# The causal part's first norm moved into the last feed-forward stage's slots, and a shorter lag in the causal input stage

## The chip, the cores and the metric

The kernel runs on 1 core of one Trainium2 chip. The metric is device time in microseconds (us); lower is better. The engines are TensorE (PE; its weight loads PEld), VectorE (DVE), ScalarE (ACT), GpSimd (POOL) and SyncE (SP), which issues the DMAs.

## The reference

x has 16 batches of 512 rows with 128 features, in fp32. Four parts follow one another, each added to x after a norm of its result:

```python
x = L0_attn_x
x = x + _layernorm(_L0_attn_ref(_layernorm(x), filt))          # a long convolution
x = x + _layernorm(_L0_ffn_ref(_layernorm(x), ...))            # 2 layers: local attention, feed-forward
x = x + _layernorm(_L1_attn_ref(_layernorm(x), w_attn, ...))   # causal attention, 16 heads of 8
x = x + _layernorm(_L1_ffn_ref(_layernorm(x), ...))            # a mixture of experts

def _layernorm(x, eps=1e-05):
    return (x - mean) / sqrt(var + eps)

# feed-forward of one layer of _L0_ffn_ref
h = shift_token(x)
h = (h - mu) / sqrt(var + 1e-05) * lg + lb
a, g = split(h @ w1 + b1, 2)
x = x + (a * gelu(g)) @ w2 + b2

# input of _L1_attn_ref
qkv = x @ w_attn + b_attn
```

The change touches two lines of it: the norm of the second part's result and its sum into x, and the norm of that x ahead of `x @ w_attn`.

## The kernel before

All of x stays in SBUF: X is x itself and S the current part's result, both 128 partitions x 64 row tiles x 128 features. A batch is 4 row tiles (TB = 4), and NB = 16. The stages run one after another: convolution, local attention and feed-forward for layer 0, the same for layer 1, causal input, causal attention, experts. A stage is one block with a hand-written instruction list for each engine; all engines meet at its end.

**Feed-forward** (`feed_forward`, lines 812 to 972) runs NB + 2 slots. In slot b VectorE makes statistics of batch b (`ln.stats`), adds the output of batch b - 2 to x_b and writes S (line 949, semaphore `upd`), makes the shift of the norm (line 149, semaphore `shifted`), then the products z of batch b - 1 (line 957) and half of the normed input h_normed of batch b (line 143, semaphore `hb`). GpSimd waits for `upd` of b - 2 and `hb` of b - 1, makes rs = (var + eps) to the power -1/2 (`ln.power`, line 137) and x_b = S + b2 (line 859, read two slots later). ScalarE makes h_t, the other half of h_normed and three GELUs; TensorE transposes, multiplies by w2 (b - 2) and by w1 (b - 1). After layer 1's last slot S holds the whole second part's result.

**Causal input** (in `causal_attention`, lines 1002 to 1231) runs slots s = 0 to 18 on items a = s, b = s - 2 (LAG_B) and c = s - 3 (LAG_Q). Item a: statistics of S (line 1188), rs and shift on GpSimd (lines 1072 and 1075), s_normed = norm of S on ScalarE (line 1136), and the sum into X on GpSimd (line 1084, semaphore `x_ok`). Item b: statistics of X (line 1192), in one set with those of a, so rs and shift are 8 wide; attn_in = norm of X on ScalarE (also line 1136), four transposes (line 1121) and their copy attn_in_t (line 1167). Item c: two q/k projections (line 1108) and v (line 1113) on TensorE. q and k are split in three bf16 parts: the first by ScalarE (line 1154), the rest by VectorE (line 1219), the second by ScalarE for q (line 1162) and GpSimd for k (line 1093), the third by VectorE in the next slot (`third`, line 1176). SP stores the parts to DRAM (line 1046) from two buffers in turn, and ScalarE waits for the store of two batches before. VectorE also writes v into S (line 1223). In slots 0 to 3 GpSimd fills the stacks of the next stage with four memsets (line 1089), each waiting for the shift of slot s + 1; the cast of line 1093 stands behind them.

Of the kernel before, what the change touches and what calls it, by code (L numbers as in the profile page):

```python
# [17 lines left out]
ALU = mybir.AluOpType  # L18
# [42 lines left out]
def program(nc, x, filt, wqkv, qsc, ksc, wo, lng, lnb, w1, b1, w2, b2, wat, bat, wpr, bpr, cenT, ebias,  # L61
# [16 lines left out]
    with ExitStack() as whole:  # L78
# [90 lines left out]
        def load_moe(sp):  # L169

            row = lambda a, n: a.rearrange("(a n) -> a n", a=1).to_broadcast([P, n])
            for name, src in (("wp", wpr), ("bp_", row(bpr, D)), ("cen", cenT), ("eb", row(ebias, NE)), ("wr", wrT),
                              ("ws", wsT)):
                whole_tile = moe[name][tuple(slice(None) for _ in src.shape)]
                sp.dma_start(whole_tile, src).then_inc(moe_in.sem, 16)
        with ExitStack() as layers:
# [66 lines left out]
        experts(nc, sb, ps, steps, env)  # L243

# [566 lines left out]
def feed_forward(nc, L, sb, ps, steps, q, env):  # L811
# [4 lines left out]
    with ExitStack() as ctx:  # L816
# [10 lines left out]
        base = L * NB  # L827

# [4 lines left out]
        with nc.Block() as block:  # L833
# [71 lines left out]
            def _(act):  # L905
                def slot(b, u, has):
# [10 lines left out]
                    if has(1):  # L917
                        act.wait_ge(q["tp"].sem, q["tp"].at(n - 1))
                        if has(2):
                            act.wait_ge(q["a"].sem, q["a"].at(n - 2))  # L920
                        act.activation(HF[:, :], TP[:, :], ACT.Identity, bias=gb[:, 1:2], scale=gb[:, 0:1])\
                            .then_inc(q["ht"].sem, 1)
                        for c, m in enumerate(CH):
# [51 lines left out]
def causal_attention(nc, sb, ps, steps, env):  # L975
# [7 lines left out]
    with ExitStack() as outer:  # L983
# [19 lines left out]
        with ExitStack() as ctx:  # L1003
            w, bqk, bv, w_in = (env[k] for k in ("wat_t", "bqk", "bv", "causal_in"))
            mhalf = env["mhalf"]
            LAG_B, LAG_Q = 2, 3
            wqk = sb("w_qk", [P, 2, D], ctx=ctx)
            bqs = sb("b_qk_scaled", [P, 2], ctx=ctx)
            T = [sb(f"s_normed{u}", [P, TB, D], ctx=ctx) for u in range(2)]
# [4 lines left out]
            st = sb("cin_pieces", [P, 2, TB, 6], ctx=ctx)  # L1014
            mv = [sb(f"cin_mv{u}", [P, 2, TB, 2], ctx=ctx) for u in range(2)]
            ve = [sb(f"cin_var{u}", [P, 2, TB], ctx=ctx) for u in range(2)]
            neg = [sb(f"cin_neg_mean{u}", [P, 2, TB], ctx=ctx) for u in range(2)]
            rs = [sb(f"cin_rs{u}", [P, 2, TB], ctx=ctx) for u in range(2)]
            sh = [sb(f"cin_sh{u}", [P, 2, TB], ctx=ctx) for u in range(2)]
# [4 lines left out]
            t_ok, x_ok, y_ok, tp, yt, vps, vst, bs_ok = (  # L1024
                steps("cin_" + n) for n in ("t_ok", "x_ok", "y_ok", "tp", "yt", "vps", "vst", "bs"))
# [8 lines left out]
            def norms(s):  # L1034
                live = [k for k, n in enumerate(items(s)[:2]) if n is not None]
                return slice(live[0], live[-1] + 1) if live else None

            flat = lambda a, k: a[:, k, :].rearrange("p k t -> p (k t)")
            SLOTS = range(NB + LAG_Q)

            with nc.Block() as block:  # L1041
# [17 lines left out]
                def _(pool):  # L1059

                    fills = [(QS[0], 0.0), (KS[0], TWO_ONES), (QS[1], 0.0), (KS[1], TWO_ONES)]
                    def power(s):
                        u, k = s % 2, norms(s)
                        if k is None:
                            return
                        pool.wait_ge(stats.sem, stats.at(s))
                        if s >= 2:

                            for done, n in zip((t_ok, y_ok), items(s - 2)[:2]):
                                if n is not None:  # L1070
                                    pool.wait_ge(done.sem, done.at(n))
                        pool.tensor_tensor(flat(rs[u], k), flat(ve[u], k), mhalf[:, 0:(k.stop - k.start) * TB],
                                           ALU.pow).then_inc(rstd.sem, 1)
                        pool.wait_ge(rstd.sem, rstd.at(s))
                        pool.tensor_tensor(flat(sh[u], k), flat(rs[u], k), flat(neg[u], k), ALU.mult)\
                            .then_inc(shifted.sem, 1)

                    power(0)
                    for s in SLOTS:
                        a, b, c = items(s)  # L1080
# [15 lines left out]
                def _(pe):  # L1096
                    pe.wait_ge(w_in.sem, 64)
                    pe.wait_ge(bs_ok.sem, 1)
                    for s in SLOTS:
                        a, b, c = items(s)  # L1100
# [24 lines left out]
                def _(act):  # L1125
# [8 lines left out]
                    def normed(u, k, outs, pieces):  # L1134
                        for t in range(TB):
                            last = act.activation(outs[:, t, :], pieces(t), ACT.Identity, bias=sh[u][:, k, t:t + 1],
                                                  scale=rs[u][:, k, t:t + 1])
                        return last

                    for s in SLOTS:  # L1140
                        a, b, c = items(s)
                        u = s % 2
                        if norms(s) is not None:
                            act.wait_ge(shifted.sem, shifted.at(s))
                        if a is not None:
                            if a >= 2:
                                act.wait_ge(x_ok.sem, x_ok.at(a - 2))
                            normed(u, 0, T[u], lambda t: S[:, a * TB + t, :]).then_inc(t_ok.sem, 1)
# [21 lines left out]
                def _(dve):  # L1170
# [8 lines left out]
                    def statistics(s):  # L1179
                        a, b = items(s)[:2]  # L1180
                        u, k = s % 2, norms(s)
                        if k is None:
                            return
                        if s:
                            dve.wait_ge(stats.sem, stats.at(s - 1))
                        if a is not None:
                            for t in range(TB):
                                last = dve.bn_stats(st[:, 0, t, :], S[:, a * TB + t, :])
                        if b is not None:
                            dve.wait_ge(x_ok.sem, x_ok.at(b))  # L1190
                            for t in range(TB):
                                last = dve.bn_stats(st[:, 1, t, :], X[:, b * TB + t, :])
# [4 lines left out]
                        for j in range(k.start, k.stop):  # L1197
                            for t in range(TB):
                                last = dve.bn_aggr(mv[u][:, j, t, :], st[:, j, t, :])
                        last.then_inc(stats.sem, 1)  # L1200
                        dve.wait_ge(stats.sem, stats.at(s, 2))
                        dve.tensor_scalar(neg[u][:, k, :], mv[u][:, k, :, 0], -1.0, None, ALU.mult)
                        dve.tensor_scalar(ve[u][:, k, :], mv[u][:, k, :, 1], EPS, None, ALU.add)\
                            .then_inc(stats.sem, 1)

                    statistics(0)
                    for s in SLOTS:
                        c = items(s)[2]
# [6 lines left out]
                        statistics(s + 1)  # L1215
                        if c is not None:
# [783 lines left out]
```

## Time and profile before

| | us |
|---|---|
| median of 3 runs | 2584.24 (2583.83 to 2590.4) |
| the profiled execution | 2586.5 |
| its span | 2584.8 |
| TensorE busy | 2360.7 (91%) |
| VectorE busy | 2105.9 (81%) |
| ScalarE busy | 1737.9 (67%) |
| GpSimd busy | 1405.4 (54%) |

The span is the time from the first to the last recorded instruction. A row of the timeline merges neighbours of one kind; the idle time before it and what ended it stand in square brackets. A granted clock of 1.00 is 2.4 GHz. A row of the windows view has the stretch, its length, then busy time (and instructions) of PE, PEld, DVE, ACT and POOL, the granted clock, the DMA engines' busy share and GB/s. Loss of time counts only on the engine that sets a stage's pace.

### The profile page before, as it was taken

To read this page: it belongs to the slowest core of one execution; us is meant where nothing else is said; L and a number is where in the kernel's file an instruction comes from. 1 tells how busy PE (TensorE), PEld (TensorE's weight loads), DVE (VectorE), ACT (ScalarE), POOL (GpSimd) and SP (SyncE) were. 2 spreads that over 40 slices of the span, in tenths; PEclk is the share of its full clock that TensorE was granted. 3 is DMA by queue.
4 is the path that set the end of the run, shared out by engine and by line. 5 is a ranking of instruction groups with operands and counts; after the bars stand their busy time and mean duration, and the time that the engine had idled before them with its cause. 6 is when DMAs were issued, how large, how long until landed. Compare 5 with 4: busy or idle time off the path is not lost. (4 is left out here: it accounts for less than half of the span.)

```text
span 2584.8 us, 61124 instructions
## 1 busy us (share of the span) xinstructions
PE 2360.7 (91%) x21440; PEld 1509.4 (58%) x21440; DVE 2105.9 (81%) x5975; ACT 1737.9 (67%) x4218; POOL 1405.4 (54%) x1491
## 2 busy tenths in 40 slices
PE   5599999999898999999989947899999999699996
PEld 2377777776565777777756624455555554444543
DVE  7688888887777888888867778888888885488886
ACT  6778777786445877778764467366666667366664
POOL 6777777775225777777742274233333334255554
PEclk8899999999899999999999978799999999799998
DMA  4011111111011111111110024222222220000000
GB/s 127 22 35 35 31 34 35 35 33 33 15 33 32 35 34 33 35 35 35 35 24 17 11 71 149 69 72 71 67 75 70 68 72 21 1 13 13 13 13 17
DMA packets 81087, 108.04 MB, mean 42 GB/s; under 512 B 31956, under 2 KB 57360, under 8 KB 76048
## 3 DMA queue, kind: packets, MB, share of 16 engines
q1 hardware_dynamic: 79744, 103.61, 15.7%
q8 instruction: 174, 2.85, 0.5%
q14 instruction: 129, 1.06, 0.1%
q10 hardware_dynamic: 1040, 0.52, 0.1%
HBM read 48.27 MB, written 16.78 MB: 25 GB/s over the span
## 5 line engine op out<-in xcount | busy, mean ns | idle before, releaser
L1451 DVE TENSOR_REDUCE maxima<-scores_a 128x1 f32<-128x512 f32 (+3 forms) x1024 | 429.4, 480 | 71.7 <-PE scores_a L1349 71.3
L548 POOL TENSOR_TENSOR rnorm<-sumsq,mhalf 128x16 f32<-128x16 f32 x128 | 372.8, 2912 | 46.1 <-DVE sumsq L788 44.9
L1331 POOL TENSOR_SCALAR_AFFINE_SELECT probs_t<-probs_t 128x384 f32<-128x384 f32 (+1 forms) x512 | 196.8, 409 | 366.1 <-ACT probs_t L1433 366.1
L1431 ACT ACTIVATE probs_t<-scores_b 128x1024 f32<-128x1024 f32 x256 | 262.3, 1025 | 162.9 <-PE scores_b L1397 162.9
L544 POOL TENSOR_TENSOR rot_a<-rot_a,rot_b 128x512 f32<-128x512 f32 x128 | 163.6, 1278 | 239.0 <-DVE rot_b L778 239.0
L1347 PE MATMUL scores_a<-k_stack,q_stack 96*128 96x512 bf16 (+3 forms) x1024 | 239.6, 310 | 8.2 <-PEq L1041 6.5
L540 POOL TENSOR_TENSOR rot_a<-rot_a,rot_b 128x512 f32<-128x512 f32 x128 | 216.6, 1692 | 0.0
L699 ACT ACTIVATE o_t<-o_ps 128x512 f32<-128x512 f32 x128 | 76.4, 597 | 192.1 <-PE o_ps L613 192.1
L1349 PE MATMUL scores_a<-mk 128*128 128x128 bf16 x1024 | 194.4, 225 | 0.0
L1397 PE MATMUL scores_b<-q_stack,k_stack 128*128 128x512 bf16 (+3 forms) x1024 | 183.5, 302 | 5.0 <-ACT probs_t L1431 4.8
L1362 PE MATMUL o_t_quad<-probs_t,values_quad 128*32 128x512 f32 (+3 forms) x2048 | 178.9, 445 | 2.6 <-POOL probs_t L1331 2.6
L1397 PEld LDWEIGHTS scores_b<-q_stack,k_stack 128*128 128x128 bf16 x1024 | 82.2, 98 | 160.4 <-ACT probs_t L1433 89.7
L638 PEld LDWEIGHTS qk_ps<-wo,o_t 128*128 128x128 f32 x1024 | 133.2, 191 | 63.2 <-ACT o_t L699 39.0
L1822 DVE SCALAR_TENSOR_TENSOR acc<-experts,gates,acc 128x128 f32<-128x128 f32 x576 | 160.0, 341 | 11.7 <-PE experts L1647 11.5
L750 DVE TENSOR_REDUCE score_neg_max<-scores_ps 128x8 f32<-128x1024 f32 x128 | 155.3, 1214 | 1.7 <-PE scores_ps L606 1.5
L1647 PE MATMUL experts<-w_routed,u_t 128*128 128x512 f32 x320 | 151.7, 597 | 3.7 <-DVE acc L1822 3.7
L137 POOL TENSOR_TENSOR ffn_ln_rs<-ffn_ln_ve,mhalf 128x4 f32<-128x4 f32 x32 | 32.6, 1019 | 225.2 <-DVE S L949 176.8
L1739 ACT ACTIVATE products<-experts_act,gates 128x128 f32<-128x128 f32 x384 | 109.3, 370 | 61.1 <-PE experts_act L1657 61.1
L718 ACT ACTIVATE probs<-scores_ps,score_neg_max 128x128 f32<-128x128 f32 x512 | 149.2, 403 | 0.1
L929 ACT ACTIVATE gelu<-g_ps,b 128x512 f32<-128x512 f32 (+1 forms) x96 | 65.5, 682 | 122.1 <-PE g_ps L894 122.0
L586 PE MATMUL o_ps<-vx,probs_t 128*64 128x65 f32 x2048 | 146.7, 225 | 0.0
L585 PE MATMUL o_ps<-v,probs_t 128*64 128x65 f32 x2048 | 146.7, 225 | 0.0
(210 smaller groups left out, 6881.0 us busy)
## 6 DMA issues: line engine op xcount, KB each, us to landing
vx<-v SPq DMA_DIRECT2D x256, 130.0 KB, 2.3
q_stack<-qk_split SPq DMA_DIRECT2D x96, 192.0 KB
k_stack<-qk_split SPq DMA_DIRECT2D x96, 192.0 KB
qk_split<-qk_parts SPq DMA_DIRECT2D x16, 768.0 KB, 3.9
out_dram<-out SPq DMA_DIRECT2D x16, 256.0 KB, 2.3
s_shifted<-S SPq DMA_DIRECT2D x32, 127.0 KB
wq<-in_L_ffn_wqkv SPq DMA_DIRECT2D x2, 768.0 KB, 5.5
q_stack<-neg_max_parts SPq DMA_DIRECT2D x96, 8.0 KB, 1.8
```

The lines of the kernel that those rows point to most:

```text
L540: pool.tensor_tensor(A1[:, Q_], A1[:, Q_], A2[:, Q_], ALU.add).then_inc(q["radd"].sem, 1)
L544: pool.tensor_tensor(A1[:, K_], A1[:, K_], A2[:, K_], ALU.add).then_inc(q["radd"].sem, 1)
L548: pool.tensor_tensor(rn[:, :], ss[:, :], mhalf[:, :], ALU.pow).then_inc(q["rn"].sem, 1)
L750: dve.tensor_reduce(mx[:, :], SCH, AX, ALU.max, negate=True).then_inc(q["nmx"].sem, 1)
L1331: pool.affine_select(diag, diag, [[0, n_], [1, P]], ALU.is_ge, 0.0, base=0, channel_multiplier=-1).then_inc(cut.sem, 1)
L1347: pe.matmul(o, q[0:MAXR, hh, i * P:(i + 1) * P], k[0:MAXR, hh, 0:(i + 1) * P], start=True, stop=False, skip_group_check=True)
L1349: last = pe.matmul(o[:, i * P:], mk[:, 5, :], mk[:, 3, :], start=False, stop=True, skip_group_check=True)
L1362: last = pe.matmul(OP[CW * c:CW * (c + 1), j * P:], VS[u][:, j, c, :], PT[u][c][:, OFT[j]:OFT[j] + (TB - j) * P], start=(j == 0), stop=(j ...
L1397: last = pe.matmul(o, k[0:FULL, hh, j * P:(j + 1) * P], q[0:FULL, hh, j * P:], start=True, stop=True)
L1431: act.activation(PT[u][c][:, 0:1024], B[:, 0:1024], ACT.Exp).then_inc(ex.sem, 1)
L1451: last = dve.tensor_reduce(MX[g][:, hh % GH, i:i + 1], A[:, OFF[i]:OFF[i] + (i + 1) * P], AX, ALU.max)
L1822: dve.scalar_tensor_tensor(ACC[n % 2][:, t, :], E[(n * FILLS + f) % len(E)][:, e, :], gt[n % 2][:, t, i:i + 1], base, ALU.mult, ALU.add)\
```

## The change

A class `FirstNorm` holds the buffers, semaphores and the four steps for one batch: statistics of S (VectorE), rs and shift (GpSimd), s_normed (ScalarE), sum into X (GpSimd). In the last layer's feed-forward stage, slot b runs statistics for batch b - 3, rs, shift and s_normed for b - 4, and the sum for b - 5. Its 18 slots get through statistics of batch 14, s_normed of 13 and the sum of 12; the rest goes on in the first slots of the causal input stage (`late + s`, late = 18). On GpSimd of both feed-forward stages `ln.power` now stands ahead of the wait for `upd`, and the new steps ahead of `ln.power`. In the causal input stage item a is gone, the norm of X is item b = s, and the projections are c = s - 1; statistics, rs and shift are 4 wide; ScalarE makes attn_in ahead of the first parts instead of behind them. The memsets also wait for the sum into X of their slot.

```diff
+    def statistics(self, dve, b, updated, base):
+        n = b - 3
+        dve.wait_ge(updated.sem, updated.at(base + n))
...
+        for t in range(TB):
+            last = dve.bn_stats(self.st[:, t, :], self.S[:, n * TB + t, :])
...
+        for t in range(TB):
+            last = dve.bn_aggr(self.mv[u][:, t, :], self.st[:, t, :])
...
+        dve.tensor_scalar(self.neg[u][:, :], self.mv[u][:, :, 0], -1.0, None, ALU.mult)
+        dve.tensor_scalar(self.ve[u][:, :], self.mv[u][:, :, 1], EPS, None, ALU.add).then_inc(self.stats.sem, 1)
...
+    def power(self, pool, b):
+        n = b - 4
...
+        pool.tensor_tensor(self.rs[u][:, :], self.ve[u][:, :], self.mhalf[:, 0:TB], ALU.pow).then_inc(self.rstd.sem, 1)
+        pool.wait_ge(self.rstd.sem, self.rstd.at(n))
+        pool.tensor_tensor(self.sh[u][:, :], self.rs[u][:, :], self.neg[u][:, :], ALU.mult)\
+            .then_inc(self.shifted.sem, 1)
...
+    def normed(self, act, b):
+        n = b - 4
...
+        act.wait_ge(self.shifted.sem, self.shifted.at(n))
+        if n >= 2:
+            act.wait_ge(self.x_ok.sem, self.x_ok.at(n - 2))
+        for t in range(TB):
+            last = act.activation(self.T[u][:, t, :], self.S[:, n * TB + t, :], ACT.Identity,
+                                  bias=self.sh[u][:, t:t + 1], scale=self.rs[u][:, t:t + 1])
+        last.then_inc(self.t_ok.sem, 1)
+
+    def add(self, pool, b):
+        n = b - 5
...
+        pool.wait_ge(self.t_ok.sem, self.t_ok.at(n))
+        xb = self.X[:, n * TB:(n + 1) * TB, :]
+        pool.tensor_tensor(xb, xb, self.T[n % 2][:, :, :], ALU.add).then_inc(self.x_ok.sem, 1)
...
@@ feed_forward, gpsimd
                     if has(0):
+                        if has(1):
+                            pool.wait_ge(q["hb"].sem, q["hb"].at(n - 1))
+                    if first:
+                        first.power(pool, b)
+                        first.add(pool, b)
+                    if has(0):
+                        ln.power(pool, n)
                         if has(2):
                             pool.wait_ge(q["upd"].sem, q["upd"].at(n - 2))
-                        if has(1):
-                            pool.wait_ge(q["hb"].sem, q["hb"].at(n - 1))
-                        ln.power(pool, n)
@@ feed_forward, scalar: behind h_t, ahead of the GELUs
+                    if first:
+                        first.normed(act, b)
@@ feed_forward, vector: behind ln.stats, ahead of the update of S
+                    if first:
+                        first.statistics(dve, b, q["upd"], base)
@@ causal_attention
-            LAG_B, LAG_Q = 2, 3
+            LAG_Q = 1
+            first, updated = env["first_norm"], env["sems_f"]["upd"]
+            x_ok, late = first.x_ok, NB + 2
...
-                return [n if 0 <= n < NB else None for n in (s, s - LAG_B, s - LAG_Q)]
+                return [n if 0 <= n < NB else None for n in (s, s - LAG_Q)]
@@ gpsimd
-                        if a is not None:
-                            pool.wait_ge(t_ok.sem, t_ok.at(a))
-                            xb = X[:, a * TB:(a + 1) * TB, :]
-                            pool.tensor_tensor(xb, xb, T[s % 2][:, :, :], ALU.add).then_inc(x_ok.sem, 1)
                         power(s + 1)
+                        first.power(pool, late + s)
+                        first.add(pool, late + s)
                         if s < 4:
                             stack, value = fills[s]
                             pool.wait_ge(shifted.sem, shifted.at(s + 1))
+                            pool.wait_ge(x_ok.sem, x_ok.at(min(late + s - 5, NB - 1)))
@@ scalar
-                            normed(u, 0, T[u], lambda t: S[:, a * TB + t, :]).then_inc(t_ok.sem, 1)
+                        if b is not None:
+                            act.wait_ge(shifted.sem, shifted.at(b))
+                            if b >= 1:
+                                act.wait_ge(tp.sem, tp.at(b - 1))
+                            for t in range(TB):
+                                last = act.activation(Y[:, t, :], X[:, b * TB + t, :], ACT.Identity,
+                                                      bias=sh[u][:, t:t + 1], scale=rs[u][:, t:t + 1])
+                            last.then_inc(y_ok.sem, 1)
+                        first.normed(act, late + s)
...
-                        if b is not None:
-                            if b >= 1:
-                                act.wait_ge(tp.sem, tp.at(b - 1))
-                            normed(u, 1, Y, lambda t: X[:, b * TB + t, :]).then_inc(y_ok.sem, 1)
@@ vector
                         statistics(s + 1)
+                        first.statistics(dve, late + s, updated, NB)
```

## Rows read from the trace of the kernel before

**Rows 1.** Windows view, the two stages, all engines: us, busy us (x instructions), clock, DMA.
```profile
1341.90:1484.85 142.95, 134.87 (x640) 84.21 (x640) 104.26 (x352) 66.27 (x129) 36.21 (x32) 0.96 0.06 14
1484.85:1620.35 135.50, 75.05 (x256) 42.91 (x256) 99.96 (x372) 89.31 (x196) 76.97 (x73) 0.76 0.36 111
```

**Rows 2.** Windows view, one slot of the last feed-forward stage, same columns.
```profile
1399.00:1407.27 8.27, 8.27 (x43) 5.20 (x41) 6.49 (x23) 4.06 (x8) 2.28 (x2) 1.00 0.07 16
```

**Rows 3.** Timeline, the same slot: start, us, engine, line, out<-in, idle before.
```profile
1401.88 0.69 DVE L949 TENSOR_TENSOR S<-ffn_out,x_b 128x512 f32<-128x512 f32 x1 [0.58 <-PE ffn_out L883]
...
1402.65 1.02 POOL L137 TENSOR_TENSOR ffn_ln_rs<-ffn_ln_ve,mhalf 128x4 f32<-128x4 f32 x1 [6.01 <-DVE S L949]
1402.74 0.69 ACT L929 ACTIVATE gelu<-g_ps,b 128x512 f32<-128x512 f32 x1 [2.76 <-PE g_ps L894]
...
1403.64 1.29 POOL L859 TENSOR_TENSOR x_b<-S,b 128x512 f32<-128x512 f32 x1
1403.70 1.25 DVE L149 SCALAR_TENSOR_TENSOR ffn_ln_sh<-ffn_ln_mv,ffn_ln_rs 128x4 f32<-128x4 f32 x1 [1.13 <-POOL ffn_ln_rs L137]
...
1404.88 0.74 DVE L957 SCALAR_TENSOR_TENSOR z<-a_ps,b,gelu 128x512 f32<-128x512 f32 x1
...
1405.54 0.97 DVE L143 TENSOR_SCALAR h_normed<-S,ffn_ln_mv,ffn_ln_rs 128x64 f32<-128x64 f32 x4
```

**Rows 4.** Timeline, start of the causal input stage, all engines.
```profile
1486.74 0.87 DVE L1188 BATCH_NORM_STATS2 cin_pieces<-S 128x6 f32<-128x128 f32 x4
...
1488.17 1.65 ACT L1136 ACTIVATE s_normed<-S,cin_sh,cin_rs 128x128 f32<-128x128 f32 x4 [2.34 <-POOL cin_sh L1075]
1488.33 0.87 DVE L1188 BATCH_NORM_STATS2 cin_pieces<-S 128x6 f32<-128x128 f32 x4
1489.90 1.26 POOL L1084 TENSOR_TENSOR X<-X,s_normed 128x512 f32<-128x512 f32 x1 [1.82 <-ACT s_normed L1136]
...
1492.47 3.51 POOL L1089 MEMSET q_stack<- 64x4096 f32 x1
1492.77 3.23 DVE L1202 TENSOR_SCALAR cin_neg_mean<-cin_mv 128x8 f32<-128x8 f32 x1
```

**Rows 5.** Timeline of TensorE, causal input stage: q/k projections 0, 4 and 15.
```profile
1504.38 3.40 PE L1108 MATMUL qk_p<-attn_in_t,w_qk 128*128 128x512 f32 x4 [0.69 <-ACT attn_in_t L1167]
...
1537.98 3.67 PE L1108 MATMUL qk_p<-attn_in_t,w_qk 128*128 128x512 f32 x4 [0.69 <-ACT attn_in_t L1167]
...
1609.35 3.50 PE L1108 MATMUL qk_p<-attn_in_t,w_qk 128*128 128x512 f32 x4 [0.69 <-ACT attn_in_t L1167]
```

**Rows 6.** Windows view, one batch each, between starts of q/k projections.
```profile
1557.72:1563.35 5.63, 3.53 (x16) 2.14 (x16) 5.53 (x24) 5.39 (x12) 3.27 (x3) 1.00 0.64 178
...
1602.35:1609.35 7.00, 5.22 (x17) 2.95 (x17) 3.40 (x6) 4.03 (x8) 0.62 (x1) 0.76 0.38 130
```

**Rows 7.** Timeline of VectorE, the batch of 5.63 us.
```profile
1558.60 0.87 DVE L1188 BATCH_NORM_STATS2 cin_pieces<-S 128x6 f32<-128x128 f32 x4
...
1561.11 1.40 DVE L1219 SCALAR_TENSOR_TENSOR qk_rest<-qk_p,b_qk_scaled,qk_parts 128x512 f32<-128x512 f32 x2
1562.43 0.68 DVE L1223 TENSOR_TENSOR S<-v_p,b_v 128x512 f32<-128x512 f32 x1
1563.03 0.68 DVE L1176 TENSOR_TENSOR qk_parts<-qk_rest,qk_parts 128x512 bf16<-128x512 f32 x1
```

**Rows 8.** Timeline of ScalarE, the same batch.
```profile
1559.10 1.33 ACT L1154 ACTIVATE qk_parts<-qk_p,b_qk_scaled 128x512 bf16<-128x512 f32 x2
1560.32 1.64 ACT L1136 ACTIVATE attn_in<-X,cin_sh,cin_rs 128x128 f32<-128x128 f32 x4
1561.89 0.63 ACT L1162 ACTIVATE qk_parts<-qk_rest 128x512 bf16<-128x512 f32 x1
1562.70 0.60 ACT L1167 ACTIVATE attn_in_t<-in_t_ps 128x512 f32<-128x512 f32 x1 [0.19 <-PE in_t_ps L1121]
```

**Rows 9.** Source view of line 1046, the stores of the q/k parts.
```profile
DMA to landing us min/median/max: 3.7/3.9/4.9
```

More of the change, by code:

```diff
@@ L175, in load_moe @@
                 sp.dma_start(whole_tile, src).then_inc(moe_in.sem, 16)
+        first_norm = FirstNorm(NB, X, S, mhalf, [sb(f"s_normed{u}", [P, TB, D]) for u in range(2)], sb, steps)
         with ExitStack() as layers:
@@ L243, in program, with __init__ @@
         experts(nc, sb, ps, steps, env)
+class FirstNorm:
+    SLOTS = 5
+    def __init__(self, NB, X, S, mhalf, T, sb, steps):
+        self.NB, self.X, self.S, self.mhalf, self.T = NB, X, S, mhalf, T
+        self.st = sb("first_pieces", [P, TB, 6])
+        self.mv = [sb(f"first_mv{u}", [P, TB, 2]) for u in range(2)]
+        self.ve, self.neg, self.rs, self.sh = (
+            [sb(f"first_{n}{u}", [P, TB]) for u in range(2)] for n in ("var", "neg_mean", "rs", "shift"))
+        self.stats, self.rstd, self.shifted = steps("first_stats", 3), steps("first_rstd"), steps("first_shifted")
+        self.t_ok, self.x_ok = steps("first_t_ok"), steps("first_x_ok")
+    def statistics(self, dve, b, updated, base):
+        n = b - 3
+        if not 0 <= n < self.NB:
+            return
+        u = n % 2
+        dve.wait_ge(updated.sem, updated.at(base + n))
+        if n >= 1:
+            dve.wait_ge(self.stats.sem, self.stats.at(n - 1))
+        for t in range(TB):
+            last = dve.bn_stats(self.st[:, t, :], self.S[:, n * TB + t, :])
+        last.then_inc(self.stats.sem, 1)
+        dve.wait_ge(self.stats.sem, self.stats.at(n, 1))
+        if n >= 2:
+            dve.wait_ge(self.shifted.sem, self.shifted.at(n - 2))
+        for t in range(TB):
+            last = dve.bn_aggr(self.mv[u][:, t, :], self.st[:, t, :])
+        last.then_inc(self.stats.sem, 1)
+        dve.wait_ge(self.stats.sem, self.stats.at(n, 2))
+        dve.tensor_scalar(self.neg[u][:, :], self.mv[u][:, :, 0], -1.0, None, ALU.mult)
+        dve.tensor_scalar(self.ve[u][:, :], self.mv[u][:, :, 1], EPS, None, ALU.add).then_inc(self.stats.sem, 1)
+    def power(self, pool, b):
+        n = b - 4
+        if not 0 <= n < self.NB:
+            return
+        u = n % 2
+        pool.wait_ge(self.stats.sem, self.stats.at(n))
+        if n >= 2:
+            pool.wait_ge(self.t_ok.sem, self.t_ok.at(n - 2))
+        pool.tensor_tensor(self.rs[u][:, :], self.ve[u][:, :], self.mhalf[:, 0:TB], ALU.pow).then_inc(self.rstd.sem, 1)
[4 more added lines that the diff above has]
+        n = b - 4
+        if not 0 <= n < self.NB:
+            return
+        u = n % 2
+        act.wait_ge(self.shifted.sem, self.shifted.at(n))
+        if n >= 2:
+            act.wait_ge(self.x_ok.sem, self.x_ok.at(n - 2))
[5 more added lines that the diff above has]
+        n = b - 5
+        if not 0 <= n < self.NB:
+            return
+        pool.wait_ge(self.t_ok.sem, self.t_ok.at(n))
+        xb = self.X[:, n * TB:(n + 1) * TB, :]
+        pool.tensor_tensor(xb, xb, self.T[n % 2][:, :, :], ALU.add).then_inc(self.x_ok.sem, 1)
@@ L827, in feed_forward @@
         base = L * NB
+        first = env["first_norm"] if L + 1 == env["DEPTH"] else None
         def run(eng, slot):
@@ L1013, in causal_attention @@
             PARTS = [sb(f"qk_parts{u}", [P, 2, 3, SEQ], BF16, ctx=ctx) for u in range(2)]
[L1014 to L1019, printed above, removed]
+            st = sb("cin_pieces", [P, TB, 6], ctx=ctx)
+            mv = [sb(f"cin_mv{u}", [P, TB, 2], ctx=ctx) for u in range(2)]
+            ve = [sb(f"cin_var{u}", [P, TB], ctx=ctx) for u in range(2)]
+            neg = [sb(f"cin_neg_mean{u}", [P, TB], ctx=ctx) for u in range(2)]
+            rs = [sb(f"cin_rs{u}", [P, TB], ctx=ctx) for u in range(2)]
+            sh = [sb(f"cin_sh{u}", [P, TB], ctx=ctx) for u in range(2)]
             TPp = ps("in_t_ps", [P, SEQ], ctx)
@@ L1132, in _ @@
                     act.wait_ge(bs_ok.sem, 1)
[L1134 to L1138, printed above, removed]
                     for s in SLOTS:
-                        a, b, c = items(s)
+                        b, c = items(s)
                         u = s % 2
[L1143 to L1147, printed above, removed]
-                            normed(u, 0, T[u], lambda t: S[:, a * TB + t, :]).then_inc(t_ok.sem, 1)
+                        if b is not None:
[7 more added lines that the diff above has]
+                        first.normed(act, late + s)
                         if c is not None:
@@ L1179, in statistics @@
                     def statistics(s):
-                        a, b = items(s)[:2]
-                        u, k = s % 2, norms(s)
-                        if k is None:
+                        u = s % 2
+                        if s >= NB:
                             return
-                        if s:
+                        if s >= 1:
                             dve.wait_ge(stats.sem, stats.at(s - 1))
[L1186 to L1192, printed above, removed]
+                        dve.wait_ge(x_ok.sem, x_ok.at(s))
+                        for t in range(TB):
+                            last = dve.bn_stats(st[:, t, :], X[:, s * TB + t, :])
                         last.then_inc(stats.sem, 1)
@@ L1196, in statistics @@
                             dve.wait_ge(shifted.sem, shifted.at(s - 2))
-                        for j in range(k.start, k.stop):
-                            for t in range(TB):
-                                last = dve.bn_aggr(mv[u][:, j, t, :], st[:, j, t, :])
+                        for t in range(TB):
+                            last = dve.bn_aggr(mv[u][:, t, :], st[:, t, :])
                         last.then_inc(stats.sem, 1)
                         dve.wait_ge(stats.sem, stats.at(s, 2))
-                        dve.tensor_scalar(neg[u][:, k, :], mv[u][:, k, :, 0], -1.0, None, ALU.mult)
-                        dve.tensor_scalar(ve[u][:, k, :], mv[u][:, k, :, 1], EPS, None, ALU.add)\
-                            .then_inc(stats.sem, 1)
+                        dve.tensor_scalar(neg[u][:, :], mv[u][:, :, 0], -1.0, None, ALU.mult)
+                        dve.tensor_scalar(ve[u][:, :], mv[u][:, :, 1], EPS, None, ALU.add).then_inc(stats.sem, 1)
                     statistics(0)
                     for s in SLOTS:
-                        c = items(s)[2]
+                        c = items(s)[1]
                         if c is not None:
```

28 lines of the change are left out of this document (10 added, 18 removed).

## The prediction, made before the changed kernel ran

> **What bounds the kernel now.** I read the busy shares by stage first. The last feed-forward stage runs from 1341.90 to 1484.85 us, the causal input stage from there to 1620.35 [rows 1]. In the first TensorE is busy for 134.9 of 143.0 us; in the second it is busy for 75.1 of 135.5, at a granted clock of 0.76, and VectorE for 100.0. One full slot of the feed-forward stage is 8.27 us long with TensorE busy for all of it, VectorE for 6.49, ScalarE 4.06, GpSimd 2.28 [rows 2]: TensorE sets its pace and the others have room. The reader is to see in its timeline where that room lies [rows 3]: VectorE waits 0.58 us for the feed-forward output, 1.13 us for rs, and then spends 1.25 us on a product of 4 elements; ScalarE is idle for 2.76 us ahead of the first GELU. I take all of it as room.
>
> The input stage has a head, a body and a tail. Head: the transposed input of batch 0 passes S norm, sum into X, X norm, two slots apart, and four 3.51 us memsets share GpSimd with them [rows 4]; q/k projection 0 starts at 1504.38, projection 4 at 1537.98, projection 15 at 1609.35 [rows 5]. Body: (1609.35 - 1537.98) / 11 = 6.49 us per batch. The body has two speeds [rows 6]: 5.63 us at clock 1.00 (2.4 GHz throughout) and about 7.0 at 0.76 (half of it at 1.2 GHz). At full clock VectorE is the limit, back to back [rows 7]; in the others TensorE's busy time goes from 3.53 to 5.22 us and pushes projection, parts, X norm and transpose back in a row.
>
> **The change in the feed-forward slots.** VectorE gains four bn_stats, four aggregates and two small tensor_scalars for batch b - 3: 1488.33 - 1486.74 = 1.59 us for the same set [rows 4]. It starts where VectorE now waits for the output, so the update of S comes 1.59 - 0.58 = 1.0 us later. GpSimd gains pow 1.02 [rows 3], a small product (0.2, estimate by the gap between the pow and what follows) and the sum into X, 1.26 [rows 4]: 2.5, so 4.8 of 8.27. They begin when h_normed of the slot before is ready (1405.54 + 0.97 = 1406.5) and end 2.7 us later, about 1409.2, just before VectorE has the variance of ln (today it has it when the 0.58 us wait begins, 1401.3; one slot on, 1409.6). The pow of ln moves ahead of the wait for the update, so rs is there when VectorE comes to the shift. Behind the moved wait for the update only x_b is queued, which its reader needs two slots later. ScalarE's four norm activations (1.65 [rows 4]) can start at 1408.3, when shift and h_t are done, and end at 1409.9; the GELU behind them starts at 1411.0. VectorE's new wait, for the update of batch b - 3, was met a slot earlier. SP's queue has nothing new.
>
> What is late next: S updated at 1411.2 to 1411.9 instead of 1410.15; the shift right behind it. The product on 4 elements takes 1.25 us today because it starts 0.06 us after x_b; it ends with x_b [rows 3]. Now x_b waits for the update's semaphore (0.08 us today) and the shift is queued right behind the update, so I take the shift at 0.17 us and z can start at 1412.1, where today it starts at 1413.15 (all one slot on from [rows 3]). VectorE's slot is then 6.49 + 1.59 - 1.05 = 7.0 of 8.27. Bounds for the stage: 0 if this order holds; if the shift still meets x_b, 8.1 of 8.27, z starts where it does today and the cost is still near 0. I take 0, with 0 to 3 us for the range. Layer 0's stage gets the new order of GpSimd's waits alone, for 0 as well, as TensorE sets its pace too.
>
> A row and a rule: small tensor_scalars, normally 0.17 us, took 3.23 us beside a memset [rows 4]. The Trainium skill, page "SBUF — State Buffer", section "Who interferes with whom", says the port pair that VectorE shares with GpSimd is an exclusive lock and that tensor_scalar can take it; "issue order, not op shape, decides who blocks". By that rule the four tensor_scalars of h_normed now meet x_b and lose up to 0.6 us; that is inside the room above, and the sum stays as it is. How it could turn the result is the third rival.
>
> **The head of the input stage.** X of batches 0 to 12 is complete when the stage begins. Statistics of X(0) take 1.57 us from 1485.14, pow and product 1.3: shift at 1488.1, where S's is today (ScalarE's first norm starts at 1488.17 [rows 4]); but that norm now makes attn_in(0). I followed the four queues with the durations of the rows. ScalarE: attn_in(0) to 1489.8, norm of S(14) 1491.0 to 1492.6 (GpSimd makes power(0), power(1), then the pow for 14), transpose copied by 1493.2. Projection 0 starts at 1493.3 instead of 1504.4. GpSimd: sum 13, memset 0 to 1495.8, power(2), pow for 15 at 1498.3, so ScalarE's norm of 15 ends at 1500.0 and parts(0) follow; the sum of 14 and memset 1 hold GpSimd until 1503.2. Projection 1 starts at 1502.8, 2 at 1509.0. Then a ring shows: the cast of q/k part 2 stands behind a memset, VectorE's third part behind the cast, and behind that the statistics, on which the next pow and memset wait. Memset 2 ends at 1512.3, cast(1) 1513.0, statistics(4) 1515.4, rest(2) 1516.7: projection 3 at 1517.4. Memset 3 in the same way: cast(2) 1520.8, statistics(5) 1523.1, projection 4 at 1525.2. So the head gains 1537.98 - 1525.2 = 12.8 us; bounds 8 (each memset slot 1 us longer) to 15.
>
> **The body.** VectorE per batch at full clock: today third 2 x 0.68 = 1.36, statistics 2.51 (1558.60 to 1561.11), rest 1.32, S 0.60 [rows 7]. The statistics fall to 1.59: 1.36 + 1.59 + 1.32 + 0.60 = 4.9 us. GpSimd loses the sum (1.26) and its pow is 4 wide, 1.02, and done before the cast is due. ScalarE loses 1.55 of its norm; Y stands ahead of the parts, where it runs beside the projection: Y, parts, p2 and transpose are 1.5 + 1.25 + 0.6 + 0.6 = 4.0 us [rows 8]. TensorE's chain is its busy time and 0.69 us for the transpose's copy [rows 5], as its transposes no longer wait for Y: 3.53 + 0.69 = 4.2 at full clock and 5.22 + 0.69 = 5.9 where the clock dips [rows 6]. So 4.9 or 5.9 per batch, against 5.63 and 7.0. Today about half are of either kind; I keep that half, since nothing in the trace prices it for a slot that is shorter and has its idle time in one piece: 5.4. Eleven periods: 11 x (6.49 - 5.4) = 12.0 us. Bounds: all at full clock 4.9, 17.5 us; all dipping 5.9, 6.5 us.
>
> The stores: a buffer of parts is reused two batches later; from third part to that use there are some 5 us, the store takes 3.7 to 4.9 to land [rows 9] plus 0.4 to issue. That is just enough, and could add some tenths in batches where loads stand beside the store. It is inside the bounds.
>
> The tail (after projection 15) keeps its operations; I take 0, up to 1.6 us of gain if its clock does not dip.
>
> **Sum.** 0 + 12.8 + 12.0 = 24.8 us; I take off 0.8 for stores. The profiled run took 2586.5 us (span 2584.8 and 1.7 around it): 2562.5. The median of the runs is 2.3 lower: 2584.2 - 24 = 2560.
>
> **Rivals.**
> 1. The body gains little, because every batch dips or waits for its store: 5.9 to 6.3 per batch. For it: the two batches without an S norm today still took 7.0 at 0.76 [rows 6]. Against: their transposes wait for Y, which goes. Gain 12.8 + 2 to 6.5, so 2565 to 2570.
> 2. The clock stays up: 12.8 + 17.5 + 1.6 = 32, so 2552. For it: TensorE would be busy 3.53 of 4.9 us instead of 3.53 of 5.63. Against: VectorE must then never be held by GpSimd.
> 3. Slower: the lock between VectorE and GpSimd in the feed-forward slots. It would have to hold h_normed behind x_b (1.26), the small tensor_scalars behind the pow (1.02) and ln's variance behind the sum (1.26), each in full: 7.0 + 3.6 = 10.6 us of VectorE per slot, 2.3 over TensorE's 8.27. Over 13 slots that is 30 us, 6 more than the gain: 2590. It decides from 10.1 us per slot. Against: in the order above these pairs miss each other by 0.2 to 0.4 us, except the first. This is the skill's rule at its worst.
> 4. The change doesn't shorten the head: the memset ring sets projection 4, not X(0), and the body moves only to 6.3 as its stores bound it. Gain 2 to 7 us, 2580. For it: two slots of the ring, 8 us each, stay. Against: in my walk the ring begins 11 us earlier.
>
> **How the numbers follow.** Forecast (gain 18 to 29) 0.66; rival 1, 0.13; rival 2, 0.12; rival 3, 0.05; rival 4, 0.04. A difference of about 0.3% (8 us) is what a measurement of this kernel can tell from none. Faster 0.92, same 0.04, slower 0.04 (rival 3 can end below that line). The range takes the forecast and the near ends of rivals 1 and 2: 2550 to 2571.
>
> **What would show it.** Right: feed-forward slots still 8.27 us with TensorE busy throughout; its shift line near 0.17 us instead of 1.25; the first TensorE work of the input stage near 1490 instead of 1502.6; projection 4 near 1525; batches of 4.9 and 5.9 us, the longer with a clock under 1. Wrong: feed-forward slots above 8.4 us with TensorE waiting for z or h_normed; ScalarE waiting for stores in the body; a full-clock batch above 5.3; the ring longer than 8 us a slot.

## The result, and the profile after

| | before | after |
|---|---|---|
| median of the runs, us | 2586.67 (4 runs) | 2557.63 (4 runs) |
| ratio | | 0.9883, 95% interval 0.9871 to 0.9895 |
| span of the profiled execution | 2584.8 | 2555.9 |

The kernel is 29 us faster; 24 were forecast, and the time lies inside the stated range. The windows view of the changed kernel, for the last feed-forward stage, the causal input stage and one feed-forward slot (columns as in [rows 1]):

```profile
1344.10:1487.05 142.95, 134.78 (x640) 84.27 (x640) 111.78 (x503) 87.74 (x185) 69.47 (x73) 0.96 0.06 14
1487.05:1591.85 104.80, 61.06 (x256) 37.62 (x256) 77.57 (x250) 66.60 (x140) 49.16 (x60) 0.87 0.45 143
1401.20:1409.47 8.27, 8.27 (x43) 5.20 (x42) 6.91 (x33) 5.58 (x12) 4.74 (x6) 1.00 0.07 17
```

The feed-forward stage takes 142.95 us as in [rows 1], with 33.3 us more busy time on GpSimd, 21.5 on ScalarE and 7.5 on VectorE, all of it beside TensorE; the slot is 8.27 us as in [rows 2]. The gain is in the input stage: 104.8 us instead of 135.5, at a granted clock of 0.87 instead of 0.76. (Both stages stand some 2.3 us later in this execution. Layer 0's feed-forward stage did so already, its first statistics at 649.5 instead of 647.0 us, where nothing had been changed yet. Half of that is a difference between executions: a second profile of the changed kernel, e7, has 648.2 there.)

The timeline of that slot, which answers to [rows 3]; it stands 2.20 us later than the one before. The update of S comes 0.8 us later in its slot than before (1404.87 - 2.20 against 1401.88):

```profile
1404.87 0.68 DVE L1031 TENSOR_TENSOR S<-ffn_out,x_b 128x512 f32<-128x512 f32 x1
...
1405.47 0.15 DVE L149 SCALAR_TENSOR_TENSOR ffn_ln_sh<-ffn_ln_mv,ffn_ln_rs 128x4 f32<-128x4 f32 x1
...
1405.64 1.27 POOL L936 TENSOR_TENSOR x_b<-S,b 128x512 f32<-128x512 f32 x1 [1.04 <-DVE S L1031]
1405.80 0.75 DVE L1039 SCALAR_TENSOR_TENSOR z<-a_ps,b,gelu 128x512 f32<-128x512 f32 x1 [0.17 <-PE a_ps L977]
...
1406.46 1.16 DVE L143 TENSOR_SCALAR h_normed<-S,ffn_ln_mv,ffn_ln_rs 128x64 f32<-128x64 f32 x4
```

The shift takes 0.15 us where it took 1.25, as it starts ahead of x_b now, and z comes 1.28 us sooner (1405.80 - 2.20 against 1404.88). In exchange h_normed meets x_b: 1.16 us for four instead of 0.97.

TensorE's timeline in the input stage, q/k projections 0, 4 and 12, answers to [rows 5]:

```profile
1495.38 3.78 PE L1180 MATMUL qk_p<-attn_in_t,w_qk 128*128 128x512 f32 x4 [2.06 <-ACT attn_in_t L1232]
...
1527.48 1.98 PE L1180 MATMUL qk_p<-attn_in_t,w_qk 128*128 128x512 f32 x4 [2.94 <-ACT attn_in_t L1232]
...
1566.56 2.98 PE L1180 MATMUL qk_p<-attn_in_t,w_qk 128*128 128x512 f32 x4 [2.38 <-ACT attn_in_t L1232]
```

And the windows view by batch, from one projection to the next (answers to [rows 6]):

```profile
1536.95:1541.67 4.72, 3.31 (x16) 2.11 (x16) 4.62 (x17) 3.87 (x9) 1.82 (x4) 1.00 0.66 213
...
1560.87:1566.56 5.69, 3.31 (x16) 2.11 (x16) 4.72 (x17) 3.91 (x9) 1.81 (x4) 1.00 0.61 183
1566.56:1572.23 5.67, 4.98 (x17) 3.13 (x17) 5.26 (x17) 3.92 (x9) 1.95 (x4) 0.70 0.54 186
1572.23:1576.48 4.25, 3.31 (x16) 2.11 (x16) 4.15 (x16) 3.87 (x9) 1.69 (x3) 1.00 0.72 198
```

Counted from VectorE's first instruction of the stage (1485.14 before, 1487.41 after) to the first matmul of the next (1620.38 and 1591.88):

| part | before | after | gain | forecast |
|---|---|---|---|---|
| head: to projection 4 | 52.84 | 40.07 | 12.8 | 12.8 |
| body: projection 4 to 15 | 71.37 (6.49 each) | 53.12 (4.83 each) | 18.2 | 12.0 |
| tail | 11.03 | 11.28 | -0.2 | 0 |

The head is as it was walked through. The body gained half as much again as forecast: one batch of eleven ran at a lowered clock, not half of them. That batch follows one that had lost 1.54 us to a store, in ScalarE's timeline:

```profile
1563.88 1.27 ACT L1223 ACTIVATE qk_parts<-qk_p,b_qk_scaled 128x512 bf16<-128x512 f32 x2 [1.54 <-DMA qk_split<-qk_parts]
```

### The profile page after: what moved, and what is told of

Its sections match the earlier page's. It is cut to its first block and busy times, and to the rows that moved or that the text cites. A ratio compares the mean times of both kernels' runs of the same rounds, so it can differ in the third digit from the quotient of the medians.

```text
span 2555.9 us, 61145 instructions
## 1 busy us (share of the span) xinstructions
PE 2336.5 (91%) x21356; PEld 1504.7 (59%) x21440; DVE 2078.3 (81%) x6003; ACT 1737.0 (68%) x4218; POOL 1410.9 (55%) x1519
## 5 line engine op out<-in xcount | busy, mean ns | idle before, releaser
L1456 PE MATMUL scores_b<-q_stack,k_stack 128*128 128x384 bf16 (+3 forms) x940 | 164.4, 294 | 16.6 <-issue 9.6
L790 ACT ACTIVATE probs<-scores_ps,score_neg_max 128x128 f32<-128x128 f32 x512 | 149.3, 403 | 0.1
L755 ACT ACTIVATE probs<-scores_ps,score_neg_max 128x128 f32<-128x128 f32 x512 | 145.9, 377 | 0.0
L657 PEld LDWEIGHTS o_ps<-v,probs_t 128*64 128x64 f32 x2048 | 128.9, 137 | 21.4 <-issue 21.1
```

The lines of the kernel that those rows point to most:

```text
L657: pe.matmul(o[WIN:P, :], PT[:, j, WIN:P], VN[t][:, h, :], start=True, stop=True)
L1456: last = pe.matmul(o, k[0:FULL, hh, j * P:(j + 1) * P], q[0:FULL, hh, j * P:], start=True, stop=True)
```

## The experiments

Two questions: what in the change shortens the body, the order of ScalarE's work (theory A) or the work taken from VectorE and ScalarE (theory B); and what kept the forecast's lower clock away. Then the feed-forward slot's room, and what is left in head and body. Each ratio is to the kernel before, on the same chip.

**e1: attn_in back behind the first parts.**

```diff
-                        if b is not None:
-                            act.wait_ge(shifted.sem, shifted.at(b))
...
-                            last.then_inc(y_ok.sem, 1)
                         first.normed(act, late + s)
...
                                                bias=bqs[:, k:k + 1]).then_inc(p1.sem, 1)
+                        if b is not None:
+                            act.wait_ge(shifted.sem, shifted.at(b))
...
+                            last.then_inc(y_ok.sem, 1)
```

> The changed kernel, with attn_in (norm of X on ScalarE) put back behind the first parts of q and k in the causal input stage; everything else as changed. Theory A (the body gains by the order: with attn_in ahead, the transposes follow the v projection at once, TensorE's chain is short and its clock stays up) expects batches of about 5.6 us at clock 1.00 and about 7 at a lower clock, mean 6 to 6.5, so 13 to 18 us more: 2570 to 2576 us. Theory B (the body gains by the work that left VectorE and ScalarE: 0.9 us of statistics, 1.55 us of norm) expects batches of 4.8 to 5.0 and 2557 to 2560 us.

Measured: 2574.1 us, ratio 0.9955 (0.9939 to 0.9972). Two of its batches:

```profile
1532.85:1539.66 6.81, 5.21 (x17) 3.00 (x17) 4.90 (x16) 4.03 (x8) 1.81 (x3) 0.75 0.62 168
1539.66:1545.30 5.64, 3.53 (x17) 2.15 (x17) 4.79 (x16) 4.03 (x8) 1.81 (x3) 1.00 0.44 157
```

From projection 4 (1527.21) to 15 (1594.24) 6.09 us each: seven of the eleven batches have the full clock and take 5.64 us, four have a lowered one and take 6.65 to 7.31. VectorE is busy for 4.79 of the 5.64 us and waits for ScalarE's parts (13.1 us in all between 1532 and 1594), so it does not set the pace here. What does is the serial chain: projection, parts, attn_in, transposes, their copy. Without the order, the removed work is worth 0.4 us per batch. The head (40.5 us from 1486.73) keeps its gain.

The full-clock batch of [rows 6] is as long, 5.63 us, but it was not the pace of the kernel before. Cut at the start of VectorE's statistics and not at TensorE's projections, most of the body before has slots of nearly one length at any clock (windows view of the kernel before):

```profile
1552.26:1558.60 6.34, 4.77 (x17) 2.91 (x16) 6.13 (x24) 5.21 (x12) 3.67 (x4) 0.78 0.39 136
1558.60:1565.08 6.48, 4.37 (x19) 2.53 (x18) 5.73 (x23) 5.79 (x14) 4.24 (x4) 1.00 0.62 166
1565.08:1571.57 6.49, 3.84 (x16) 2.28 (x15) 5.73 (x24) 5.46 (x13) 4.23 (x4) 0.78 0.41 140
1571.57:1577.91 6.34, 5.05 (x17) 3.04 (x16) 6.18 (x23) 5.26 (x12) 3.67 (x4) 0.69 0.55 171
```

The seven slots from 1545.78 to 1590.73 take 6.34 to 6.49 us each, and the only thing that VectorE waits for in them is GpSimd's cast, as here:

```profile
1564.36 0.69 DVE L1176 TENSOR_TENSOR qk_parts<-qk_rest,qk_parts 128x512 bf16<-128x512 f32 x1 [0.65 <-POOL qk_parts L1093]
```

So in these slots VectorE and GpSimd together set the pace of the kernel before. TensorE's 5.63 us are a batch in which it catches up after one of about 7.

**e2: the kernel before, with attn_in ahead of the parts.**

```diff
+                        if b is not None:
+                            if b >= 1:
+                                act.wait_ge(tp.sem, tp.at(b - 1))
+                            normed(u, 1, Y, lambda t: X[:, b * TB + t, :]).then_inc(y_ok.sem, 1)
                         if c is not None:
                             if c >= 2:
                                 act.wait_ge(stored[c % 2].sem, 16 * (c // 2))
...
                                                bias=bqs[:, k:k + 1]).then_inc(p1.sem, 1)
-                        if b is not None:
-                            if b >= 1:
-                                act.wait_ge(tp.sem, tp.at(b - 1))
-                            normed(u, 1, Y, lambda t: X[:, b * TB + t, :]).then_inc(y_ok.sem, 1)
```

> The kernel before, with attn_in put ahead of the first parts; the first norm stays in the causal input stage, lags 2 and 3 stay. Theory A (order) expects VectorE's 5.6 to 5.7 us per batch with hardly a dip of the clock, so 7 to 10 us less than before: 2576 to 2579 us. Theory B (work) expects 6.5 us per batch and the time of before, 2586 us within 2.

Measured: 2581.1 us, ratio 0.9976 (0.9966 to 0.9986): 6 us less than before, which is less than theory A said and more than theory B. One batch in the windows view, then GpSimd and VectorE in it:

```profile
1535.57:1542.06 6.49, 3.53 (x16) 2.14 (x16) 5.74 (x25) 5.45 (x12) 4.24 (x5) 1.00 0.50 165
```

```profile
1540.28 1.65 POOL L1072 TENSOR_TENSOR cin_rs<-cin_var,mhalf 128x8 f32<-128x8 f32 x1 [0.97 <-DVE cin_var L1203]
1542.00 0.77 POOL L1075 TENSOR_TENSOR cin_sh<-cin_rs,cin_neg_mean 128x8 f32<-128x8 f32 x1
1542.72 0.61 POOL L1093 CAST qk_parts<-qk_rest 128x512 bf16<-128x512 f32 x1
```

```profile
1542.03 0.68 DVE L1176 TENSOR_TENSOR qk_parts<-qk_rest,qk_parts 128x512 bf16<-128x512 f32 x1
1543.36 0.69 DVE L1176 TENSOR_TENSOR qk_parts<-qk_rest,qk_parts 128x512 bf16<-128x512 f32 x1 [0.65 <-POOL qk_parts L1093]
```

At full clock, and with the serial chain cut, a batch still takes 6.49 us. It is the ring of VectorE and GpSimd that the kernel before has too: the pow is 8 wide and takes 1.65 us, the small product behind it takes 0.77 beside VectorE's third part, so the cast is late and VectorE waits 0.65 us for it before it can make the statistics that the next pow needs. From projection 4 to 13 a batch takes 6.45 us against 6.38 before, so the order alone gains nothing there. The 6 us come from the head (1.7 us) and from the two batches behind projection 13, which have no S norm any more. The first of them:

```profile
1593.65:1598.38 4.73, 3.31 (x16) 2.11 (x16) 4.63 (x17) 3.87 (x9) 1.81 (x4) 1.00 0.70 181
```

The next takes 4.11 us; the kernel before needs 6.91 and 7.00 for the two. Here the order is new and the work gone, and the batch is that of the changed kernel. Neither theory stands alone, as each change takes out another limit: VectorE and GpSimd held a batch at 6.34 to 6.49 us, the serial chain with its lowered clocks holds it at 6.09 (e1). Less work alone gives 0.4 us, order alone nothing while the S norm runs, both together 1.66. Which piece of the removed work (statistics, pow or sum) shortens the ring most was not run.

**e3: VectorE's statistics doubled.**

```diff
                         for t in range(TB):
+                            dve.bn_stats(st2[:, t, :], X[:, s * TB + t, :])
+                        for t in range(TB):
                             last = dve.bn_stats(st[:, t, :], X[:, s * TB + t, :])
```

> The changed kernel, with the four bn_stats of X in the causal input stage made a second time into a tile that nobody reads (0.79 us of VectorE per batch). If VectorE sets the body, batches go from 4.73 to about 5.5 us and the head's ring grows by as much per slot: 10 to 12 us more, 2568 to 2570 us, with clock 1.00 in nearly all batches if the order of TensorE's work keeps it up. If it is the amount of TensorE's idle time that decides the clock (2.2 us of 5.5 instead of 1.4 of 4.73), dips come back in about half of the batches, at about 6: 2571 to 2574 us. If TensorE's chain or the stores set the body, less than 4 us more.

Measured: 2566.0 us, ratio 0.9920 (0.9903 to 0.9936), 8.4 us over the changed kernel's median. Two batches:

```profile
1547.95:1553.45 5.50, 3.31 (x17) 2.12 (x17) 5.40 (x21) 3.88 (x9) 1.82 (x4) 1.00 0.56 162
1553.45:1559.13 5.68, 4.99 (x17) 2.96 (x17) 5.58 (x21) 4.14 (x9) 1.95 (x4) 0.70 0.57 186
```

The 0.79 us come through almost whole (4.73 to 5.50), so VectorE sets the changed kernel's body; the time is still 2 us under the least that was expected for that. The clock falls again in four of the eleven batches, at the projections that start at 1530.81, 1553.45, 1569.95 and 1580.95, after TensorE had been idle for 3.16, 2.19, 2.19 and 2.02 us. After the same 2.19 us it also stayed up:

```profile
1547.95 1.98 PE L1181 MATMUL qk_p<-attn_in_t,w_qk 128*128 128x512 f32 x4 [2.19 <-ACT attn_in_t L1233]
1553.45 3.28 PE L1181 MATMUL qk_p<-attn_in_t,w_qk 128*128 128x512 f32 x4 [2.19 <-ACT attn_in_t L1233]
```

The amount of idle time counts, then, and not the order alone: e1, with the old order and 1.42 + 0.69 = 2.11 us idle per full-clock batch, has four lowered batches too. Here such a batch takes 5.68 instead of 5.50 us, and the next one 5.32, so that nothing is lost over the two: with the transposes right behind the v projection, the slower TensorE fits into VectorE's time. In e1, where the serial chain sets the pace, a lowered batch costs 1.0 to 1.7 us.

**e4: GpSimd's wait for the update of S back ahead of ln's pow.**

```diff
                     if has(0):
-                        ln.power(pool, n)
                         if has(2):
                             pool.wait_ge(q["upd"].sem, q["upd"].at(n - 2))
+                        ln.power(pool, n)
```

> The changed kernel, with GpSimd's wait for the update of S put back ahead of the pow of ln; the first norm's steps stay ahead of both. If the feed-forward slot has room only because that wait was moved, VectorE needs 6.49 + 1.59 + 1.13 (waiting for rs again) = 9.2 us per slot, the shift line is back at 1.25 us, TensorE waits for z or h_normed, and 13 slots cost 12 us: about 2570 us. If the move is worth nothing, slots stay 8.27 us: 2556 to 2560 us.

Measured: 2567.5 us, ratio 0.9926 (0.9910 to 0.9943). One feed-forward slot in the windows view, and what TensorE and VectorE met in it:

```profile
1402.21:1411.26 9.05, 8.52 (x43) 5.04 (x41) 7.78 (x33) 5.69 (x12) 4.70 (x6) 1.00 0.07 15
```

```profile
1407.93 1.23 DVE L149 SCALAR_TENSOR_TENSOR ffn_ln_sh<-ffn_ln_mv,ffn_ln_rs 128x4 f32<-128x4 f32 x1 [1.13 <-POOL ffn_ln_rs L137]
...
1409.87 1.09 PE L977 MATMUL a_ps<-h_t,w 128*85 128x512 f32 x2 [0.53 <-DVE z L1039]
```

The slot is 9.05 us and TensorE waits for z. The moved wait is what pays for the first norm in these slots: without it a third of the gain is gone. Layer 0's stage got the same edit but has no first norm, and it keeps its length: 142.8 us from its first statistics to its last update of S, as in the changed kernel.

**e5: the cast ahead of the memset of its slot**, with a wait for the cast ahead of the memset.

```diff
+                        if c is not None:
+                            pool.wait_ge(rest.sem, rest.at(c))
+                            pool.tensor_copy(PARTS[c % 2][:, 1, 1, :], Rm[1][:, :]).then_inc(p2[1].sem, 1)
                         if s < 4:
...
+                            if c is not None:
+                                pool.wait_ge(p2[1].sem, p2[1].at(c))
                             pool.memset(stack[64:P, :, :].bitcast(F32), value).then_inc(set_ok.sem, 1)
                             pool.wait_ge(set_ok.sem, s + 1)
-                        if c is not None:
-                            pool.wait_ge(rest.sem, rest.at(c))
-                            pool.tensor_copy(PARTS[c % 2][:, 1, 1, :], Rm[1][:, :]).then_inc(p2[1].sem, 1)
```

> The changed kernel, with GpSimd's cast of q/k part 2 put ahead of the memset of its slot. If the ring of the head is cast behind memset, third part behind cast, statistics behind third part, then projection 3 comes some 2 us and projection 4 some 4 us sooner (counted from the stage's start: 38 and 36 us instead of 40.1 for projection 4), and the time is 2553 to 2554 us. What stays late is the pair of small tensor_scalars behind the memset. If memset and pow alone set the head, nothing changes: 2557 us.

Measured: 2555.5 us (2551.2 to 2556.0), ratio 0.9873 (0.9856 to 0.9890). In its profile projection 4 starts 35.6 us after the stage's start (1521.85 - 1486.30) instead of 40.1: the ring is cast, third part, statistics, as walked through. The time is above the 2553 to 2554 us expected (the profile is of the fastest of the four executions): the median is 2.7 us under that of the changed kernel run beside it (e7), and the intervals overlap, so the gain in time is not shown by the runs.

**e6: three buffers for the parts.**

```diff
-            PARTS = [sb(f"qk_parts{u}", [P, 2, 3, SEQ], BF16, ctx=ctx) for u in range(2)]
+            PARTS = [sb(f"qk_parts{u}", [P, 2, 3, SEQ], BF16, ctx=ctx) for u in range(3)]
...
-                            if c >= 2:
-                                act.wait_ge(stored[c % 2].sem, 16 * (c // 2))
+                            if c >= 3:
+                                act.wait_ge(stored[c % 3].sem, 16 * (c // 3))
```

> The changed kernel, with three buffers for the q/k parts instead of two, so that ScalarE waits for the store of three batches before. If stores cost the body one late projection and the dip of the clock behind it (batches of 5.69, 5.67 and 4.25 us where 4.73 each would do), 1.4 us less, and up to 3 with the other waits for stores: 2554.5 to 2556 us, and no line of ScalarE waiting for the store. If those waits are only moved to another place, 2557 to 2558 us.

Measured: 2555.0 us, ratio 0.9869 (0.9852 to 0.9886). No activation waits for a store any more, and from projection 6 to 14 every batch is 4.73 us, at full clock. Here too the intervals overlap; the size fits what was expected, but the runs can't tell it from none.

**e7: the changed kernel again.**

> The changed kernel itself, beside the others on one chip: 2556 to 2559 us, ratio to the kernel before 0.987 to 0.990. Its body runs at clock 1.00 in nearly all batches again if the clock's state follows from the order of the work; if the first profile was a lucky one, dips in several batches and up to 5 us more.

Measured: 2558.1 us, ratio 0.9885 (0.9867 to 0.9903). Again one projection with a lowered clock between 4 and 15 (3.31 us long, at 1555.37), again behind a batch that had waited for a store (1.10 us), so the first profile was no lucky one.

**e8: three buffers, the cast ahead, and the memsets in eight halves.**

```diff
+                        for h in {0: (0, 1)}.get(s, (s + 1,) if s < 7 else ()):
+                            stack, value = fills[h // 2]
...
+                            half = slice(h % 2 * GH, (h % 2 + 1) * GH)
+                            pool.memset(stack[64:P, half, :].bitcast(F32), value).then_inc(set_ok.sem, 1)
+                            pool.wait_ge(set_ok.sem, h + 1)
```

> The changed kernel with three part buffers, the cast ahead of the memset, and the four memsets cut in eight halves of about 1.75 us: two in slot 0, one in each of slots 1 to 6. If the ring with the whole memsets is what holds projections 3 and 4, the head's slots fall to 5 to 6 us, projection 4 starts 7 us sooner, and with the stores' 1.4 us the time is 2548 to 2551 us. If the halves hold VectorE's small tensor_scalars in twice as many slots, half of it is given back: 2552 to 2555 us.

Measured: 2546.0 us, ratio 0.9833 (0.9816 to 0.9851): 12 us under the changed kernel run beside it, 2 us more than expected, and the two intervals don't touch. GpSimd in one of its slots:

```profile
1510.87 0.61 POOL L1159 CAST qk_parts<-qk_rest 128x512 bf16<-128x512 f32 x1
1511.62 1.80 POOL L1167 MEMSET k_stack<- 64x2048 f32 x1
1514.36 1.02 POOL L1147 TENSOR_TENSOR cin_rs<-cin_var,mhalf 128x4 f32<-128x4 f32 x1 [0.93 <-DVE cin_var L1265]
```

A half of 1.80 us ends before the variance is due, and GpSimd is the one that waits. Projection 4 starts at 33.0 us (1520.81 - 1487.78) instead of 40.1, 7 us sooner as expected; the batches from there to projection 14 are 4.73 us without an exception; the tail is 9.5 instead of 11.3 us, as the last parts wait for no store. This is the best version of the study.

## Why the prediction was right, and where it was wrong

- **Feed-forward slots at no cost: right.** 8.27 us. The shift at 0.17 us (0.15) and VectorE's 7.0 (6.91) came out as worked; the update of S came 0.8 us later and not 1.0, as the first norm's statistics took 1.47 us there and not 1.59. And e4 shows the 9.2 us that the slot would need otherwise (9.05 measured).
- **The lock between VectorE and GpSimd.** The Trainium skill, page "SBUF — State Buffer", section "Who interferes with whom", would have the h_normed tensor_scalars blocked by x_b. The trace agrees: 1.16 us for four instead of 0.97, a loss of 0.2 us where up to 0.6 was allowed, inside the slot's room. The third rival, its worst case, did not happen: the other pairs missed each other.
- **The head: right to 0.1 us**, 12.8 forecast and measured, with the ring of memset, cast, third part and statistics where it was put: counted from the stage's start, each of projections 0 to 4 began within 0.2 us of the walk. e5 and e8 bear the ring out by taking it apart.
- **The body: mis-sized.** 12.0 us were forecast and 18.2 measured. The step that failed is "I keep that half": batches at a lowered clock were one in eleven. Seven others took 4.72 to 4.89 us, where 4.9 was forecast (the statistics take 1.47 us in the body, not 1.59), one was late by a store (5.69), and the last two took 4.25 and 4.12. This is the body of rival 2, which had a chance of 0.12 and 17.5 us; 18.2 is 0.7 beyond that bound. The clock went with the idle time: one gap of 1.4 us per batch here, where e1 and e3 have 2.1 to 2.2 and lose the clock in four batches of eleven.
- **What bounds the batch before: wrong.** The prediction has two paces, VectorE "back to back" at full clock and TensorE's chain when the clock dips. From 1545.78 to 1590.73 there was one: VectorE and GpSimd took 6.34 to 6.49 us per slot at any clock, VectorE waiting 0.65 us for the cast in four of seven slots, and the lowered clock cost nothing there. The serial chain was a second limit behind it (e1). The starting point of the sum did not hang on that reading, as it was the measured mean, 6.49. And 4.9 was right as the next bound, since e3 shows VectorE setting the body after the change.
- **Stores and tail: mis-sized.** "Just enough" nearly held in the body: waits of 3.6 us in four batches, and a mean of 4.83 us where 4.73 would do, 1.1 us in all; the one batch that was much later by its store also came ahead of the one lowered clock. The last batch waited 3.1 us more, in the tail, which takes 9.5 us instead of 11.3 without that wait (e8). So stores cost some 3 us, where 0.8 was taken off. e6's profile has neither store waits nor a lowered clock from projection 5 on.
- **The total: near in part by luck.** 2560 was forecast and 2557.6 measured, while the gain was 29 and not 24: the forecast counted from 2584.2, and the kernel before took 2586.7 in the runs of the result. The two stages gained 30.7 us by the profiles, 6 more than the 24.8 of the sum, nearly all of it in the body; the spans differ by 28.9.

## What to carry to other kernels

A stage held by TensorE at full clock is the place for another stage's small work, but the wait that orders the other engines there may have to move first: here it was worth 10 us of the 29. Where two rings through different engines have nearly the same length, taking out one shows little; test each alone and both together. Read a stage's pace on the engine whose slots are equally long: the 5.63 us between two projections was TensorE catching up, and VectorE's 6.34 to 6.49 us was the pace. A long instruction on a shared in-order queue is best cut to the size of the gap it stands in, and put behind what others wait for.

## What the runs showed of the hardware

- The granted clock in the input stage went with TensorE's idle time before a projection. In the changed kernel's body it stayed at 1.00 behind 1.41 to 1.58 us of idle time; after 2.0 to 2.4 us it was often lower (e3, the changed kernel's batch 12). It is not a fixed rule: in e3 it also stayed at 1.00 behind 2.19 and 2.01 us, and projection 4 of the changed kernel ran at full clock after 2.94 us idle.
- What a lowered clock costs is set by how much of TensorE's work is on the path that sets the pace: 1.0 to 1.7 us per batch in e1, nothing over two batches in e3, and nothing in the slots of the kernel before in which VectorE and GpSimd set the pace.
- A pow on GpSimd took 1.02 us for 4 elements per partition and 1.65 for 8; a memset of 64 x 4096 fp32 3.51 us and its half 1.80.
